# An audio tower on one core: the third stage as an unrolled three-chunk pipeline with two buffers for the normalised rows

## The edit

The steps are written out one by one; `x1` is a pair of buffers used by the parity of the chunk, the even one in the space of `u_hi` that chunk 4 fills later. The last two sums of the cosine layer (`last_w2`) move from the end of a step to the start of the next. Quantising is split in `quantise_scale` and `quantise_round` (the body of `quantise` before and after its wait for `span_ready`), so that the product of the next tile (`gated`), norms and residual sums of other chunks stand between the halves. The feed-forward norm's scaling moves from DVE to ACT (`x3`), the gate's sums move from PSUM bank 7 to the end of bank 4, and on POOL 28 scatters in a row follow `z2` in step 6 where 4 followed `z2` and 24 followed `y2`. Removed lines, which the listing above has, are left out below.

```diff
 SPARE = EXPERTS * TOK
 META = 16
 AHEAD = 4
-NORMS = ("x", "y1", "z1", "z2", "y2")
-ACT_NORMS = ("y1", "z2")
+NORMS = ("x", "x3", "y1", "z1", "z2", "y2")
+ACT_NORMS = ("x3", "y1", "z2")
 EPS = 1e-5
...
-        x1 = nxt("x1", [P, CT, D])
+        x1 = [at("x1_even", U0 + (CHUNKS - 2) * CW, [P, CT, D]), nxt("x1_odd", [P, CT, D])]
...
-        def pipeline(eng, step):
...
+        def pipeline(step):
+            for i in range(CHUNKS + 2):
+                step(i, i < CHUNKS, 1 <= i <= CHUNKS, i >= 2)
...
+            def scale_norm(kind, c):
+                nm = norms[kind]
+                pool.wait_ge(s["var_" + kind], c + 1)
+                ins = nc.gpsimd.tensor_tensor(nm["rstd"][:, :], nm["var_eps"][:, :], neg_half[:, :], ALU.pow)
+                if kind in ACT_NORMS:
+                    ins.then_inc(s["scale_" + kind], 1)
+                    pool.wait_ge(s["scale_" + kind], c + 1)
+                    ins = nc.gpsimd.tensor_tensor(shift[kind][:, :], neg_mean[kind][:, :], nm["rstd"][:, :], ALU.mult)
+                ins.then_inc(s["rstd_" + kind], 1)
             def step(i, X, Y, Z):
...
+                for kind, there, c in (("y1", Y, i - 1), ("y2", Y, i - 1), ("z1", Z, i - 2), ("z2", Z, i - 2),
+                                       ("x3", x_follows(i, X), i + 1)):
+                    if there:
+                        scale_norm(kind, c)
+                    if i == CHUNKS and kind == "z2":
+                        pool.wait_ge(s["slots_ready"], 1)
+                        pool.wait_ge(s["weights_ready"], 1)
+                        pool.wait_ge(s["table_ready"], 16)
+                        scatter(range(0, 7))
+                    if i == CHUNKS + 1 and kind == "z1":
+                        scatter(range(7, 8))
+            scale_norm("x3", 0)
+            pipeline(step)
...
                 if X:
                     span(PER * i + 1, xe[:, :, :], xa[:, :, :])
...
                 if Y:
                     normalise("y1", t_a, y).then_inc(s["y1_normed"], 1)
...
                     act.wait_ge(s["y1_normed"], y + 1)
                     A(t_c[:, :, :], t_a[:, :, :], ACT.Identity, bias=to_round[:, 0:1], scale=INV_TWO_PI).then_inc(s["turns_ready"], 1)
                     act.wait_ge(s["turns_ready"], 2 * y + 1)
                     A(t_c[:, :, :], t_c[:, :, :], ACT.Identity, bias=to_round[:, 1:2]).then_inc(s["turns_ready"], 1)
                 if X:
...
+                    act.wait_ge(s["xqT_ps"], i + 1)
+                    A(xqT[:, :, :], ps[:, 0:2, :], ACT.Copy).then_inc(s["xqT_ready"], 1)
                 if Y:
                     cosine(0)
                 if X:
+                    silu(0)
                     tile_span(i, 0)
...
                     silu(1)
+                    silu(2)
                     hidden(0)
                 if Y:
                     cosine(1)
...
                     act.wait_ge(s["qcT_ps"], i)
                     A(qcT[0:QC, :], ps[0:QC, 5, :], ACT.Copy).then_inc(s["qcT_ready"], 1)
...
                     for j in range(4):
                         relu(j)
                 if X:
+                    tile_span(i, 1)
+                    silu(3)
                     hidden(1)
+                if Z:
+                    normalise("z2", x1[z % 2], z).then_inc(s["u_ready"], 1)
+                if X:
                     tile_span(i, 2)
...
+                if x_follows(i, X):
+                    normalise("x3", xa, i + 1).then_inc(s["xn_ready"], 1)
+                if Z:
+                    act.wait_ge(s["uT_ps"], z + 1)
+                    if z == CHUNKS - 2:
+                        act.wait_ge(s["u_stored"], 16 * (z + 1))
+                    A(t_b[:, :, :].rearrange("p a b -> p (a b)"), psf[:, 5 * 512:7 * 512], ACT.Copy).then_inc(s["uT_f32"], 1)
+                    A(u_hi[:, :, z * CW:(z + 1) * CW], ps[:, 5:7, :], ACT.Copy).then_inc(s["uT_hi"], 1)
+                if X:
                     hidden(2)
                     tile_span(i, 3)
                 if Y:
...
+                    for j in range(4, 8):
+                        relu(j)
                 if X:
                     hidden(3)
...
+            normalise("x3", xa, 0).then_inc(s["xn_ready"], 1)
+            pipeline(step)
...
+            def gated(c, t):
                 n = CT * c + t
...
+                if n > 1:
+                    dve.wait_ge(s["hqT_ps"], n - 1)
                 dve.wait_ge(s["silu_ready"], n + 1)
...
+                V.tensor_tensor(f_t[t % 2][:, :], g_t[:, :], psf[:, 1024 + FI:1024 + 2 * FI], ALU.mult).then_inc(s["gu_used"], 1)
+            def scale_tile(c, t):
+                dve.wait_ge(s["gu_used"], CT * c + t + 2)
+                quantise_scale(f_t[t % 2][:, :], FI // BLK)
+            def round_tile(c, t):
+                quantise_round(f_t[t % 2][:, :], FI // BLK, PER * c + t + 2).then_inc(s["hq_ready"], 1)
             def add_down(c, t):
                 wait_alone(dve, s["dn_ready"], CT * c + t + 1)
...
+                hv = h[:, c * CT + t, :]
+                V.tensor_tensor(hv, psf[:, 768:1024], hv, ALU.add).then_inc(s["dn_used"], 1)
+                if t == CT - 1:
+                    dve.wait_ge(s["dn_used"], CT * (c + 1))
...
+            def tile_stats(c):
+                for t in range(CT):
+                    ins = V.bn_stats(norms["x3"]["stats"][:, t, :], h[:, c * CT + t, :])
+                od.step(ins, s["waited"])
+            def chunk_stats():
+                nm = norms["x3"]
+                for t in range(CT):
+                    ins = V.bn_aggr(nm["mv"][:, t, :], nm["stats"][:, t, :])
+                od.step(ins)
+                V.tensor_scalar(neg_mean["x3"][:, :], nm["mv"][:, :, 0], -1.0, None, ALU.mult)
+                V.tensor_scalar(nm["var_eps"][:, :], nm["mv"][:, :, 1], EPS, None, ALU.add).then_inc(s["var_x3"], 1)
             def step(i, X, Y, Z):
                 y, z = i - 1, i - 2
...
+                ahead = x_follows(i, X)
+                hy, hz = (h[:, c * CT:(c + 1) * CT, :] if there else None for c, there in ((y, Y), (z, Z)))
+                cs = t_c[:, :, 0:HD]
                 if Y and not X:
                     gate_choice(0)
                 if X:
...
+                    dve.wait_ge(s["xn_ready"], i + 1)
+                    quantise_scale(flat(xa), 64)
                 if Y:
...
+                    add_down(y, CT - 1)
+                    norm_stats("y1", tiles(hy), "var_y1")
+                if X:
+                    quantise_round(flat(xa), 64, PER * i + 1).then_inc(s["xq_ready"], 1)
+                if i == 0:
+                    for n, (hi, lo, raw) in enumerate(zip(shared(0), shared(1), shared_raw())):
+                        dve.wait_ge(s["shared_hi"], n + 1)
+                        V.tensor_tensor(lo, raw, hi.bitcast(F32), ALU.subtract).then_inc(s["shared_ready"], 1)
+                if Y:
+                    dve.wait_ge(s["turns_ready"], 2 * y + 2)
                     if X:
...
                         dve.wait_ge(s["xq_ready"], i + 1)
...
+                    less_turns(t_c[:, :, :], t_c[:, :, :], t_a[:, :, :], xc[:, :, :])
+                if Y and not X:
+                    gate_weights(0)
+                    slots(0)
+                if Y:
+                    running_products(t_c[:, :, :].rearrange("p t (g d) -> p (t g) d", d=HD), y, 0)
+                    od.step(V.tensor_tensor(t_c[:, :, :], t_c[:, :, :], t_a[:, :, :], ALU.add))
+                if X:
+                    gated(i, 0)
+                if Y:
+                    norm_stats("y2", tiles(t_c), "var_y2")
+                if X:
+                    scale_tile(i, 0)
                 if Z:
                     dve.wait_ge(s["w2_ready"], CT * z + CT)
                     for a, bank in ((0, 7), (2, 5)):
...
+                        ins = V.tensor_tensor(t_b[:, a:a + 2, :], ps[:, bank, :].rearrange("p (t d) -> p t d", t=2), x1[z % 2][:, a:a + 2, :], ALU.add)
                     od.step(ins, s["waited"])
...
+                    norm_stats("z1", tiles(t_b), "var_z1")
+                if X:
+                    gated(i, 1)
+                    round_tile(i, 0)
                 if Y:
...
+                    if y > 1:
+                        dve.wait_ge(s["u_stored"], 16 * (y - 1))
+                    xy = x1[y % 2]
+                    od.step(affine_norm("y2", xy, t_c, 0, 1, y))
+                    od.step(V.tensor_scalar(cs, xy[:, :, 0:HD], INV_TWO_PI, ROUND, ALU.mult, ALU.add))
                     od.step(V.tensor_scalar(cs, cs, ROUND, None, ALU.subtract))
...
+                    less_turns(cs, cs, xy[:, :, 0:HD], t_a[:, :, 0:HD])
                     running_products(cs, y, 1)
                     V.tensor_copy(qc_pack[:, :, 0:HD].bitcast(F32R), cs)
                     od.step(V.tensor_copy(qc_pack[:, :, 32:32 + HD].bitcast(F32R), cs))
                     V.tensor_tensor(qc_pack[:, :, 64:64 + HD], cs, qc_pack[:, :, 0:HD], ALU.subtract).then_inc(s["qc_ready"], 1)
...
+                if Z:
```

(159 more changed lines are left out.)

100 lines of the change are left out of this document (16 added, 84 removed).

## The program it belongs to

```python
def fp4_quant_dequant(x):            # blocks of 16 along the row
    scale = max(max(|block|) / 6, 1e-12)
    return nearest grid value of (block / scale) * scale

def _L0_ffn_ref(x, w_gate, w_up, w_down):
    gate = fp4_linear(x, w_gate)     # 256 -> 704
    y = fp4_linear(x, w_up)
    h = jax.nn.silu(gate) * y
    return fp4_linear(h, w_down)     # 704 -> 256

def _L1_attn_ref(x, ...):
    xh = x.reshape(B, T, 16, 16)
    attn_out = jnp.cumprod(jnp.cos(xh), axis=-1).reshape(B, T, C)
    x1 = layer_norm(x + attn_out, gamma1, beta1)
    q = jnp.cumprod(jnp.cos(x1[..., :16]), axis=-1)
    h = jnp.einsum('btq,fq->btf', q, w1) + b1
    ffn_out = jnp.einsum('btf,cf->btc', jax.nn.relu(h), w2) + b2
    return layer_norm(x1 + ffn_out, gamma2, beta2)

h = h + _L0_ffn_ref(_layernorm(h), ...)
h = h + _L1_attn_ref(_layernorm(h), ...)
h = h + _L1_ffn_ref(_layernorm(h), ...)   # gate, 4 of 8 experts, shared expert
```

## Baseline

| what | value |
|---|---|
| time, median of 3 runs | 1716.77 us (1716.47 to 1717.98) |
| profiled execution, its own time / span of its trace | 1718.8 us / 1716.9 us |
| busy in the span: PE, DVE, ACT, POOL | 1490.0, 1159.6, 670.7, 549.7 us |
| 530.00 to 612.00 us: PE, DVE, ACT, POOL busy | 64.80, 62.47, 26.52, 7.48 us; granted clock 0.88 |
| 612.00 to 698.00 us: PE, DVE, ACT, POOL busy | 67.03, 63.61, 26.66, 8.69 us; granted clock 0.90 |
| 777.00 to 861.00 us: PE, DVE, ACT, POOL busy | 38.47, 39.47, 19.13, 39.76 us; granted clock 0.67 |
| DVE idle from 614.97 to 696.83 us, waiting for ACT's spans (`xe`) | 1.71, 0.85, 0.86, 2.24, 2.76 us |
| the same, waiting for PE (`ps`: last sums, down projection) | 2.80 (last sums), 2.74 (down) us |
| the same, waiting for POOL's `rstd` / ACT's cosine | 1.12, 0.98 / 0.60 us |

### Profiler output for the unedited kernel

How to read it: one execution, slowest core, us unless ns; L and a number is a source line. 1 busy time by engine, 2 the same in 40 slices (tenths; PEclk the granted TensorE clock), 3 DMA queues, 4 the chain that set the end, 5 groups by cost and what they waited for, 6 DMA issues and landing times.

```text
span 1716.9 us, 23671 instructions
## 1 busy us (share of the span) xinstructions
PE 1490.0 (87%) x7938; PEld 1155.5 (67%) x7938; DVE 1159.6 (68%) x2183; ACT 670.7 (39%) x968; POOL 549.7 (32%) x484
## 2 busy tenths in 40 slices
PE   5779999677787878683579999999999999999998
PEld 4643443344554545453468888888888889999997
DVE  4654774678777777776265576767766776777875
ACT  1313455432423242333111234433443436767763
POOL 0001122000101010104577223554454436666651
PEclk8855999788888889996779999999999999999999
DMA  3310000100000000000021144455455447777774
GB/s 117 129 38 0 0 0 1 52 1 0 13 1 12 0 12 0 13 1 15 16 71 31 53 140 123 124 146 143 105 146 142 139 95 228 211 214 229 217 223 123
DMA packets 53575, 142.77 MB, mean 83 GB/s; under 512 B 19410, under 2 KB 35922, under 8 KB 48068
## 3 DMA queue, kind: packets, MB, share of 16 engines
q1 hardware_dynamic: 29332, 112.48, 18.5%
q0 software_dynamic: 24192, 29.64, 9.7%
HBM read 118.47 MB, written 26.25 MB: 84 GB/s over the span
## 4 chain that ended last, share of the span: by engine, by line
PE 43%; issue 22%; DVE 14%; POOL 11%; ACT 5%; DMA 3%; SPq 1%; DVEq 0%; ACTq 0%; POOLq 0%
POOL acc L679 5%; PE ps L1721 5%; PE ps L1643 5%; PE ps L1683 4%; PE ps L335 4%; PE ps L337 4%; PE ps L336 4%; PE ps L1607 3%; PE ps L1698 3%; POOL x_rows_g L665 3%; DMA tabs_n<-table 2%; PE ps L1535 2%; PE ps L1593 2%; PE ps L1866 1%; PE ps L1867 1%
## 5 line engine op out<-in xcount | busy, mean ns | idle before, releaser
L335 PE MATMUL ps<-u_hi,w_hi 128*128 128x256 f32 (+2 forms) x968 | 337.2, 348 | 15.4 <-DVE prod_t L1456 8.2
L336 PE MATMUL ps<-u_lo,w_hi 128*128 128x256 f32 (+2 forms) x968 | 331.9, 343 | 0.0
L337 PE MATMUL ps<-u_hi,w_lo 128*128 128x256 f32 (+2 forms) x968 | 331.9, 343 | 0.0
L679 POOL DMA_INDIRECT acc<-e_rows,scatter_ids x110 | 195.7, 1779 | 296.4 <-ACT e_rows L917 194.6
L335 PEld LDWEIGHTS ps<-u_hi,w_hi 128*128 128x128 f32 x968 | 183.5, 190 | 40.5 <-DVE prod_t L1456 8.7
L337 PEld LDWEIGHTS ps<-u_hi,w_lo 128*128 128x128 f32 x968 | 184.1, 190 | 23.0
L1456 DVE TENSOR_TENSOR prod_t<-act_t,ps 128x512 f32<-128x512 f32 x138 | 94.7, 686 | 155.2 <-ACT act_t L895 154.8
L336 PEld LDWEIGHTS ps<-u_lo,w_hi 128*128 128x128 f32 x968 | 183.7, 190 | 21.2
L895 ACT ACTIVATE act_t<-ps 128x512 f32<-128x512 f32 x138 | 82.0, 595 | 270.0 <-PE ps L337 270.0
L1866 PE MATMUL ps<-w,hid_hi 128*128 128x256 f32 x552 | 154.3, 285 | 0.0
L1867 PE MATMUL ps<-w,hid_hi 128*128 128x256 f32 x552 | 153.3, 283 | 0.0
(11 more groups left out here) (287 smaller groups left out, 2945.0 us busy)
## 6 DMA issues: line engine op xcount, KB each, us to landing
raw_w<-e_w SPq DMA_DIRECT2D x39, 1416.0 KB, 6.1
raw_w<-e_w SPq DMA_DIRECT2D x39, 768.0 KB, 5.6
xT<-x_cols SPq DMA_DIRECT2D x6, 512.0 KB, 5.9
h<-x_rows SPq DMA_DIRECT2D x6, 512.0 KB, 6.6
u_dram<-x SPq DMA_DIRECT2D x6, 512.0 KB, 2.6
acc<-h SPq DMA_DIRECT2D x6, 512.0 KB, 2.7
out<-acc SPq DMA_DIRECT2D x5, 512.0 KB, 7.3
x_rows_g<-u_dram,gather_ids POOLq DMA_INDIRECT x110, 3.1
```

The source lines that it names most:

```text
L335: nc.tensor.matmul(outp, st_hi, mv_hi, start=start, stop=False)
L336: nc.tensor.matmul(outp, st_hi, mv_lo, start=False, stop=False)
L337: return nc.tensor.matmul(outp, st_lo, mv_hi, start=False, stop=stop)
L679: nc.gpsimd.indirect_dma_start(acc, bass.IndirectOffsetOnAxis(ap=scatter_ids[:, n:n + 1], axis=0), e_rows[:, t, :], None, compute_op=ALU.a ...
```

## Timing with the edit

The edit hardly moved the run time (+0.32%).

The changed kernel takes 1721.87 us (median of 7 runs, 1721.67 to 1722.50) against 1716.47 us before (7 runs, 1715.32 to 1717.98). The ratio is 1.0032, with a 95% interval from 1.0021 to 1.0043: it is slower by about 5 us. It lies 14 us above the upper end of the forecast range. Stage 4 now starts at 863.21 us in the profiled execution, against 860.71 in the earlier trace rows.

A forecast was written before the change was run, and what follows sets the result against it. The prediction took VectorE to set the pace where the change acts. Steps 1 to 5 giving 28 us, less 3 us lost at the end, made 25 us and a forecast of 1692 us, range 1677 to 1708.

The forecast's parts named there:

- steps 1 to 5: Loop steps of stage 3, each about 76 us, 6 less than before; together claimed to give about 28 us.
- step 0: First step of stage 3: claimed to gain nothing, as the first down projection is waited for directly.
- the end: Last sums to stage 4: no gain, 2 or 3 us lost, with GpSimd held 36 us by 28 scatters.
- VectorE's own work: Occupied part of VectorE in a loop step: claimed to go from about 65 to about 64 us.
- its waits: VectorE's idle time in a loop step: 17 us before; the waits opened by the change claimed together 12 us.
- last down projection: New VectorE wait in a loop step, for the last down projection: claimed 1 us.
- third tile's span: New VectorE wait in a loop step, for the third tile's span behind the z2 scaling: claimed 1.5 us.
- gate: New wait in a loop step, for the gate's scores behind the last rel sums on TensorE: claimed about 3 us.
- turns: New wait in a loop step, for the cosine layer's turns, now almost directly after the y1 norm: about 3 us.
- large cosine: New wait in a loop step, for the cosine, formerly under a tile's product: claimed 2 to 3 us.
- Step 6: Last step of stage 3: claimed about 15 us won by being shorter, then waited away again behind the scatters.
- The way to a slower kernel that the prediction named: Turn and cosine waits at double price every step, scatters costing 15 us more than hidden: 1724 us; slower chance 0.11.

## Looking back

### Why the prediction was wrong

The prediction said 1692 us, range 1677 to 1708; measured were 1721.87 us, 5.4 us more than before and not 24 less. It had steps 1 to 5 win 28 us, step 0 win nothing and the end lose 2 to 3 us.

The kernel is slower because the five steps won only 6.3 us and the way to the last sums only 6.2 us, and two losses were larger: step 0 is 8.35 us longer, and 8.6 us go behind the last sums, where GpSimd's scatters hold back the last z1 root. That makes stage 3 4.48 us longer.

**The main cause of the miss: in a middle step the new waits are as large as the old ones.** A middle step (steps 2 to 4), from one first norm of the cosine layer to the next, fell from 81.8 us to 79.0 to 80.5 us and not to 76. That VectorE's own work would fall to about 64 us was right, it fell from 65.05 to 62.89 us. That its waits would fall from 17 to 12 us was wrong: they were 16.1, 16.5 and 17.6 us in the three middle steps. The changed order takes the z norms' work from between the y1 norm and the turns, where it had covered one long chain, and leaves the chain bare: last tile, transposes, copy, down projection, y1 norm, roots, turns, cosine, product of tile 0. It also puts the last tile's sum ahead of the rounding of the next rows, which stood in front of it before, and VectorE now waits for it. With the gate's sums alone moved behind the last tile on TensorE, the kernel took 1713.13 instead of 1721.87 us, and three middle steps took 75.5 to 77.0 us. That one ordering was worth 8.7 us. About 6.9 us of it, an estimate from the matmuls' durations, is the clock: the last tile's twelve down-projection matmuls went from 5.54, 4.74 and 5.79 us in these steps back to 3.05 us each. The order of the z norms and of the last sum was not put back alone, so for them the cause is read from the traces.

**The terms that were mis-sized**, forecast and then measured in the third middle step: last down projection 1 and 4.52 us; span of the fourth tile not named and 2.98; small cosine not named and 1.88 (0.70 in the two steps before); third tile's span 1.5 and 0.32; gate 3 and 1.97; turns 3 and 3.30; large cosine 2 to 3 and 2.30. The five named terms sum to 10.5 to 11.5 us, which the forecast called 12. The two waits that it feared most, turns and cosine, had the right price. The largest miss, the down projection, is in part the clock: the twelve matmuls of the last tile took 5.79 us at a granted clock of 0.50, and those of the tile before 3.05 us at 1.00. Before, the last tile's took 3.05 us too. That is 2.74 us of the 4.52; the price of 1 us had no low clock in it.

**Step 0 was said to gain nothing; it lost 8.35 us.** The direct wait for the first down projection was named, but not priced; it took 7.16 us. Not seen was that the first rows' scaling, moved to ScalarE, queues behind 4.03 us of copies for the shared expert; VectorE began to quantise 5.3 us later than before. With the first down projection's sum alone put a tile later, the stage was 4.1 us shorter and the kernel took 1719.65 us, 2.2 us less.

**The end's net was right by luck, its two parts were not.** Step 6 was to win 15 us and a wait of 17 to 18 us to take them back; the way to the last sums became 6.2 us shorter, and 8.6 us were lost behind them. The 28 scatters in a row hold GpSimd until 844.3 us, and the last z1 root, whose variance was there at 835.7, starts 2.4 us later than before although the sums ahead of it ended 6.1 us earlier. From the last first norm to stage 4 it is 2.46 us more, as forecast. With 8 of the 28 moved ahead of the z2 root that stands in front of them, and nothing else, the kernel took 1713.84 us: 8.0 us were waited away there.

**The sum.** Steps 1 to 5 won 6.3 us together and not 28 (1.1, 2.8, 2.5 and 1.3 us, and the fifth lost 1.3), and step 0 lost 8.35 us and not nothing. The two misses are 21.7 + 8.35 = 30 us; from the forecast to the measured time it is 29.9.

The way to a slower kernel that the prediction named, doubled turn and cosine waits and a scatter block that costs 15 us more than it hides, ended at 1724 us, near the measured time, and is not what happened: turns and cosine stayed at their price, others were added, and the end cost 2.46 us. With the scatters split, the first sum later and the gate last, all three, the kernel took 1699.25 us, 1% less than before; what is left to 1692 is not taken apart here. That filling VectorE's idle time is not enough was shown by putting the z1 sums and statistics into the cosine's 2.3 us wait: the wait went, waits of 3.0 to 4.3 us for a Silu came, and the kernel took 1729.55 us, 7.7 us more than the changed one. The Trainium skill, "Perfetto Trace Analysis", Optimization Strategy, advises to find the gaps on the limiting engine and make what they wait for start sooner. Here the edit that made the last down projection start sooner won, and the one that only filled a gap lost.

### What to carry to other kernels

A wait that gets other work in front of it is only moved, if the work behind it feeds another engine that feeds this one again: follow the loop once round (product, `gate_up`, Silu, next product) before counting the idle time as won. When work is taken from a slot, list what it had covered there and price each chain that it leaves bare, with the durations at the clock that the new gaps will give. And a run of cheap issues on a helper engine (28 times 1.26 us) belongs where that engine is idle, not ahead of the one root that the critical chain needs from it.

### What was not expected of the hardware

The change moved the low clock within a step: TensorE was busier from 692 to 720 us (21.69 us, 17.70 before) at a granted clock of 0.91 (0.88 before), but had only 0.80 from 670 to 692 us (1.00 before), and twelve equal matmuls took 3.05 or 5.79 us within 8 us of one another. In the first of them the granted clock was 1.00, in the last 0.50. Taking 1.85 us of small gate matmuls from ahead of them brought them back to 3.05 us in all three steps where it was done, and in the step where it was not they still took 4.73 us. Which gap makes the difference the runs don't show.
